# The output projection of a gated attention kernel from two half-precision parts, with the work around it moved

## What was changed

The output weights are loaded at the start of the first stage, scaled and split there into two half-precision parts by VectorE with the others (`wo_half`). In `attend` the normalised outputs are split into two half-precision parts (`o_half`) by GpSimd, for the last sequence by VectorE, and the projection makes three products of parts for each half of its contraction. In the first stage the terms are ordered anew: queries are completed with their low parts, then keys, then values. The maxima are turned in slot 3 of a half-step, not 2; projected tiles are made in slots 9, 13, 17, 21, 25, 29, 33 and 41; the store of the output and the loads of residual and gate come in half-step 5, not 4.

```diff
@@ scale_projections
-                dve.wait_ge(proj_weights_in, 3 * 16)
-                for n, w in enumerate((wq, wk, wv)):
+                dve.wait_ge(proj_weights_in, 4 * 16)
+                for n, w in enumerate((wq, wk, wv, wo)):
...
-                weights = ((wq, wq_half), (wk, wk_half), (wv, wv_half))
+                weights = ((wq, wq_half), (wk, wk_half), (wv, wv_half), (wo, wo_half))
@@ project_chunk
-                for last in range(2):
-                    rows, weights = (xn_high, xn_low)[last], (0,) if last else (0, 1)
-                    if last:
+                terms = [(xn_high, 0), (xn_high, 1), (xn_low, 0)]
+                for part in (terms[:2], terms[2:]):
+                    if part[0][0] is xn_low:
                         pe.wait_ge(xn_low_done, KD * (n + 1))
                     for r in range(2):
...
-                            for a in weights:
+                            for rows, a in part:
                                 ins = pe.matmul(psum[:, bank], wq_half[:, a, k, r * P:(r + 1) * P], rows[:, sub, k],
...
+                for w_parts, bank in ((wk_half, PROJ[2][0]), (wv_half, V_BANK)):
+                    for k in range(KD):
+                        for n_term, (rows, a) in enumerate(terms):
+                            for s in range(2):
+                                ins = pe.matmul(psum[s * KV:(s + 1) * KV, bank, 0:HALF], w_parts[:, a, k],
+                                                rows[:, sub, k, s * HALF:(s + 1) * HALF],
+                                                start=(k == 0 and n_term == 0), stop=(k == KD - 1 and n_term == 2))
+                    ins.then_inc(proj_done, 1)
@@ first stage, tensor
-            pe.wait_ge(proj_weights_scaled, 9)
+            pe.wait_ge(proj_weights_scaled, 11)
@@ attend
-    TURN_KT = 2
-    PROJECT = {5 + 3 * n: (n // QT, n % QT) for n in range(KT)}
+    TURN_KT = 3
+    PROJECT = {s: (n // QT, n % QT) for n, s in enumerate((9, 13, 17, 21, 25, 29, 33, 41))}
@@ sync
-            sp.dma_start(wo[:], w_o.rearrange("(k p) n -> p k n", p=P)).then_inc(wo_in, 16)
...
-                        if hs == HALF_STEPS // 2:
+                        if hs == HALF_STEPS // 2 + 1:
@@ tensor, project
-                for k in range(2):
-                    ins = pe.matmul(psum[:, use % S_BANKS, 0:dim], o_norm_t[:, hq, k, t * P:(t + 1) * P], wo[:, k],
-                                    start=(k == 0), stop=(k == 1))
+                products = [(o_half[:, hq, o, k, t * P:(t + 1) * P], wo_half[:, w, k])
+                            for k in range(2) for o, w in ((0, 0), (0, 1), (1, 0))]
+                for n, (lhs, rhs) in enumerate(products):
+                    ins = pe.matmul(psum[:, use % S_BANKS, 0:dim], lhs, rhs, start=(n == 0), stop=(n == len(products) - 1))
...
-            pe.wait_ge(wo_in, 16)
@@ scalar, read_projection
-                nc.scalar.copy(y_b[:, tile], psum[:, use % S_BANKS, 0:dim]).then_inc(s_read, 1)
+                nc.scalar.activation(y_b[:, tile], psum[:, use % S_BANKS, 0:dim], ACT.Copy, scale=y_scale[:, 0:1]).then_inc(s_read, 1)
@@ vector: last_normalise does the three operations below for the last sequence
@@ gpsimd, normalise
+                done = HALVES * b + half + 1
-                nc.gpsimd.tensor_tensor(o_norm_t[:, half], o_b[:, half], inv_wide[:, half], ALU.mult).then_inc(norm_done, 1)
+                nc.gpsimd.tensor_tensor(o_b[:, half], o_b[:, half], inv_wide[:, half], ALU.mult).then_inc(o_scaled, 1)
+                pool.wait_ge(o_scaled, done)
+                nc.gpsimd.tensor_copy(o_half[:, half, 0], o_b[:, half]).then_inc(o_high, 1)
+                pool.wait_ge(o_high, done)
+                nc.gpsimd.tensor_tensor(o_half[:, half, 1], o_b[:, half], o_half[:, half, 0], ALU.subtract).then_inc(norm_done, 1)
...
-                    if b and s == 2:
+                    if b and s == 3:
                         normalise(b - 1, 0)
```

More of the change, by code:

```diff
@@ L173, in first_reductions, with project @@
                 self.reduce_max(dve, unit // self.UNITS, unit % self.UNITS, unit, use)
-def project(nc, psum, ident, maxima, x, w_q, w_k, w_v, w_gate_t, w_up_t, w_down_t, q_parts, k_parts, v_out, gate_out):
+def project(nc, psum, ident, maxima, x, w_q, w_k, w_v, w_o, wo_half, y_scale, w_gate_t, w_up_t, w_down_t, q_parts, k_parts,
+            v_out, gate_out):
     tokens, dim = x.shape
@@ L204, in project @@
     W_TOP = 2.0 ** 13
+    V_TOP = 2.0 ** 6
     assert (dim * EXACT) * WEIGHT_SCALE * (dim * EXACT) * H_SCALE < 65504
-    assert dim ** 0.5 * XN_SCALE < 65504
+    assert dim ** 0.5 * XN_SCALE < 65504 and 2 * dim * V_TOP < 65504
     assert 2 * KV == P and KD == 2 and CHUNKS % 2 == 0 and CHUNKS >= 4 and T * KV <= BANK
@@ L228, in project @@
         wv_half = sb("wv_half", [P, 2, KD, KV], F16)
+        wo = sb("wo", [P, KD, dim])
         w_int = sb("w_int", [P, 3, KD * hidden], I32)
@@ L250, in project @@
         parts = sb("parts", [P, 3, 2, BANK], F16)
[L251 to L257, removed]
+        tops = sb("tops", [P, 4])
+        tops_wide = sb("tops_wide", [P, 4, P])
+        tops_power = sb("tops_power", [P, 4])
+        tops_back = sb("tops_back", [P, 4])
+        unscale = sb("unscale", [P, 2])
+        tops_all = sb("tops_all", [P, 4])
+        tops_safe = sb("tops_safe", [P, 4])
         roots = sb("roots", [P, 2])
@@ L368, in _ @@
             sp.dma_start(wv[:], w_v.rearrange("(k p) n -> p k n", p=P)).then_inc(proj_weights_in, 16)
+            sp.dma_start(wo[:], w_o.rearrange("(k p) n -> p k n", p=P)).then_inc(proj_weights_in, 16)
             for dst, w in zip(views(w_int), (w_gate_t, w_up_t, w_down_t)):
@@ L425, in scale_projections @@
                 dve.wait_ge(tops_step, 1)
-                nc.vector.tensor_copy(tops_wide[:], tops[:].unsqueeze(2).to_broadcast([P, 3, P])).then_inc(tops_step, 1)
+                nc.vector.tensor_copy(tops_wide[:], tops[:].unsqueeze(2).to_broadcast([P, 4, P])).then_inc(tops_step, 1)
                 dve.wait_ge(tops_turned, 1)
-                nc.vector.tensor_reduce(tops_all[:], psum[:, 6, 0:3 * P].rearrange("p (w n) -> p w n", w=3), AX.X,
+                nc.vector.tensor_reduce(tops_all[:], psum[:, 6].rearrange("p (w n) -> p w n", w=4), AX.X,
                                         ALU.max).then_inc(tops_step, 1)
@@ L442, in scale_projections @@
                 for n, (w, w_parts) in enumerate(weights):
-                    dve.wait_ge(proj_weights_scaled, 3 + n)
+                    dve.wait_ge(proj_weights_scaled, 4 + n)
                     nc.vector.tensor_copy(w_parts[:, 0], w[:]).then_inc(proj_weights_scaled, 1)
                 for n, (w, w_parts) in enumerate(weights):
-                    dve.wait_ge(proj_weights_scaled, 6 + n)
+                    dve.wait_ge(proj_weights_scaled, 8 + n)
                     nc.vector.tensor_tensor(w_parts[:, 1], w[:], w_parts[:, 0], ALU.subtract).then_inc(proj_weights_scaled, 1)
@@ L458, in scale_projections @@
                                             1.0 / (W_TOP * XN_SCALE), ALU.mult, ALU.mult).then_inc(unscale_known, 1)
-                nc.vector.tensor_scalar(unscale[:, 2:3], tops_power[:, 2:3], 1.0 / (W_TOP * XN_SCALE), None,
+                nc.vector.tensor_scalar(y_scale[:], tops_power[:, 3:4], tops_power[:, 2:3], 1.0 / (W_TOP * V_TOP), ALU.mult,
                                         ALU.mult).then_inc(unscale_known, 1)
@@ L567, in project_chunk @@
                         bank = PROJ[r][0]
-                        if not last:
+                        if part[0][0] is xn_high:
                             pe.wait_ge(gate_done, 2 * (n - 2) + r + 1 + gate0)
                         for k in range(KD):
-                            for a in weights:
+                            for rows, a in part:
                                 ins = pe.matmul(psum[:, bank], wq_half[:, a, k, r * P:(r + 1) * P], rows[:, sub, k],
-                                                start=(not last and k == 0 and a == 0), stop=(last == 1 and k == KD - 1))
-                        if last:
+                                                start=(rows is xn_high and a == 0 and k == 0),
+                                                stop=(rows is xn_low and k == KD - 1))
+                        if part[0][0] is xn_low:
                             ins.then_inc(proj_done, 1)
[L576 to L584, removed]
+                for w_parts, bank in ((wk_half, PROJ[2][0]), (wv_half, V_BANK)):
[6 more added lines that the diff above has]
+                    ins.then_inc(proj_done, 1)
             def turn_v(n):
@@ L654, in _ @@
             pe.wait_ge(tops_step, 2)
-            for n in range(3):
+            for n in range(4):
                 ins = pe.transpose(psum[:, 6, n * P:(n + 1) * P], tops_wide[:, n], ident[:])
             ins.then_inc(tops_turned, 1)
-            pe.wait_ge(proj_weights_scaled, 9)
+            pe.wait_ge(proj_weights_scaled, 11)
             project_chunk(0, 0)
@@ L695, in copy_projections @@
```

(33 more changed lines are left out.)

## The computation

```python
# x: (16, 1024, 256), 16 heads of 16 in 4 groups, hidden 768, integer feed-forward weights
xn = layernorm(x)
q, k, v = xn @ Wq, xn @ Wk, xn @ Wv          # k, v: 4 groups, each for 4 heads
weights = softmax(q @ k.T / 4)               # per head, 1024 x 1024
s = (weights @ v) @ Wo
h = silu(xn @ w_gate.T / 127) * (xn @ w_up.T / 127)
g = silu(h @ w_down.T / 127)
out = x + s * g
```

## Baseline

| | us |
|---|---|
| median of 3 executions | 3299.25 (3298.69 to 3300.59) |
| the profiled execution, time / span | 3298.63 / 3296.8 |
| busy TensorE / VectorE / ScalarE / GpSimd | 3156.5 / 2777.4 / 2593.7 / 697.6 |
| output projection (L965), 512 instructions, busy | 146.6 |
| at the start, VectorE on `wq` (128x512): reduce, scale, cast, subtract | 0.68, 0.49, 0.43, 0.69 |
| from the first normalisation to the first product of the gate stage | 9.78 to 38.34 |
| GpSimd normalisation of one half (L1098) | 2.34 |

### Its profile

One profiled execution on the slowest core, in us unless ns is written; L12 is line 12 of the kernel. 1 busy time (PEld: TensorE's weight loads), 2 busy tenths in 40 slices (PEclk: granted clock), 3 DMA queues, 4 the chain that ended last, 5 costly groups with the idle time before them and its releaser, 6 DMA issues.

```text
span 3296.8 us, 75617 instructions
## 1 busy us (share of the span) xinstructions
PE 3156.5 (96%) x29764; PEld 1093.1 (33%) x29764; DVE 2777.4 (84%) x3011; ACT 2593.7 (79%) x5025; POOL 697.6 (21%) x903
## 2 busy tenths in 40 slices
PE   6999999988999999999999999999999999999997
PEld 3555555551222222222222222222222222222222
DVE  6555555559999999989999999999999999899992
ACT  2443444436989898989899999999998989898986
POOL 3544455430020202020101111110102020202012
PEclk9999999997999999999999999999999999999999
DMA  2222222231222222323242322222222222232321
GB/s 93 82 89 89 80 84 81 89 99 29 73 69 86 61 90 56 95 54 104 51 105 68 84 78 67 81 67 83 71 82 67 88 60 88 57 95 54 103 56 66
DMA packets 323492, 253.62 MB, mean 77 GB/s; under 512 B 126848, under 2 KB 283776, under 8 KB 323200
## 3 DMA queue, kind: packets, MB, share of 16 engines
q1 hardware_dynamic: 323200, 249.56, 27.7%
HBM read 155.06 MB, written 93.32 MB: 75 GB/s over the span
## 4 chain that ended last, share of the span: by engine, by line
PE 65%; ACT 10%; issue 2%; DMA 0%; POOL 0%; DVE 0%; ACTq 0%; POOLq 0%; SPq 0%
PE psum L946 31%; PE psum L933 18%; PE psum L123 11%; ACT probs L1040 8%; PE psum L965 4%; ACT o_sum L1015 2%; PE psum L956 1%; DMA inv_wide<-inverses 0%; DMA inverses<-inv_b 0%; DMA wo<-w_o 0%; DVE minus_max L152 0%; POOL o_norm_t L1098 0%; POOL y_b L1105 0%; DMA sum_b<-outputs 0%; ACTq L1039 0%
## 5 line engine op out<-in xcount | busy, mean ns | idle before, releaser
L152 DVE TENSOR_REDUCE minus_max<-psum 128x1 f32<-128x1024 f32 x2048 | 2351.0, 1214 | 143.5 <-PE psum L123 116.0
L1040 ACT ACTIVATE probs<-psum 128x512 f32<-128x512 f32 x4096 | 2193.9, 597 | 192.7 <-PE psum L933 121.4
L946 PE MATMUL psum<-probs,v_ones 128*32 128x256 f32 x16384 | 1309.4, 391 | 50.3 <-ACT o_sum L1015 50.3
L933 PE MATMUL psum<-q_stack,k_stack 50*128 50x512 f16 x4096 | 1250.0, 383 | 4.7 <-DMA wo<-w_o 4.7
L123 PE MATMUL psum<-k_stack,q_stack 48*128 48x512 f16 x4096 | 1225.4, 386 | 15.4 <-DVE minus_max L152 14.3
L946 PEld LDWEIGHTS psum<-probs,v_ones 128*32 128x32 f32 x16384 | 327.6, 108 | 848.0 <-issue 427.8
L933 PEld LDWEIGHTS psum<-q_stack,k_stack 50*128 50x128 f16 x4096 | 252.5, 94 | 865.5 <-ACT probs L1040 738.4
L1089 POOL CAST max_parts<-max_turned 16x128 f16<-16x128 f32 x127 | 35.5, 280 | 1644.5 <-ACT max_turned L1024 1644.5
L597 PE MATMUL psum<-xn_high,w_half 128*128 128x512 f16 x768 | 292.9, 381 | 9.6 <-issue 9.6
L468 DVE SCALAR_TENSOR_TENSOR h_t<-psum,silu_gate 128x512 f32<-128x512 f32 x192 | 132.7, 691 | 197.2 <-ACT silu_gate L707 197.2
L597 PE MATMUL psum<-xn_low,w_half 128*128 128x512 f16 x768 | 292.7, 381 | 0.0
(11 more groups left out here) (94 smaller groups left out, 1471.9 us busy)
## 6 DMA issues: line engine op xcount, KB each, us to landing
q_stack<-q_parts SPq DMA_DIRECT2D x768, 64.0 KB, 2.6
outputs<-o_sum SPq DMA_DIRECT2D x128, 256.0 KB, 2.0
x_t<-x SPq DMA_DIRECT2D x32, 512.0 KB, 4.1
q_parts<-parts SPq DMA_DIRECT2D x64, 256.0 KB, 2.3
gate_rows<-gate_t SPq DMA_DIRECT2D x32, 512.0 KB, 3.1
x_b<-x SPq DMA_DIRECT2D x16, 1024.0 KB, 7.8
gate_b<-gate_rows SPq DMA_DIRECT2D x16, 1024.0 KB, 10.7
o_b<-outputs SPq DMA_DIRECT2D x64, 256.0 KB
```

Source lines behind the costliest of these rows:

```text
L152: self.nc.vector.tensor_reduce(self.minus_max[:, half, unit:unit + 1], self.psum[:, bank:bank + 2].rearrange("p a n -> p (a n)"), AX.X, AL ...
L933: pe.matmul(psum[:, use % S_BANKS], maxima.k_stack[rows, g, kt * P:(kt + 1) * P], maxima.q_stack[rows, g, half, HEAD_AT[j]], start=True, s ...
L946: ins = pe.matmul(psum[32 * j:32 * j + 32, O_BANK, queries], maxima.v_ones[:, g, kt], probs[:, kt % NR, HEAD_AT[j], queries], start=(kt == ...
L1040: nc.scalar.activation(probs[:, kt % NR, j], psum[:, use % S_BANKS], ACT.Exp, scale=SCORE_SCALE).then_inc(s_read, 1)
```

## Timing with the edit

The edit saved 2.3% of the run time.

The changed kernel takes 3224.93 us (median of four, 3223.57 to 3225.77) against 3298.97 us in the same rounds: a ratio of 0.9774, 95% interval 0.9758 to 0.9791, 74 us less. The profiled execution has a span of 3223.7 us, 73.1 us under that of before.

A forecast was written before the change was run, and what follows sets the result against it. TensorE was taken to set the pace in the attention stage, without waiting for VectorE. Terms 47 + 23 + 5 - 3 = 72 us off, a few us taken back for tiles meeting ScalarE's copy, gave 3229 us, range 3213 to 3252.

The forecast's parts named there:

- cheaper projections: Attention loop, output projection: each projected tile takes 0.39 us less on TensorE, 47 us for the 120 tiles inside the loop.
- completing the queries first: Gate stage: VectorE's low parts come about 1 us earlier, removing some 0.75 us in each of 31 chunks, 23 us.
- the two starts: Output weights: their load no longer holds the first scores, 4.7 us off; preparing them at the start adds about 3 us.
- a few us given back: Attention loop: five of eight tiles now meet ScalarE's copy of the output sums, expected to cost a few us.
- The tile: Output projection: 1.06 us before; afterwards six half-precision products 0.11 to 0.12 us apart, 0.67 us, so 0.39 us less.
- the wait that was named: Gate stage: TensorE's next work, after the last value product at about 207.7, starts at 208.50, behind VectorE's low parts.
- The low half of the next chunk: Gate stage: GpSimd has it ready by the time the queries are completed first; no separate size given.
- GpSimd's longer normalisation: Attention loop: three steps on GpSimd, some 6 us, start six slots ahead of their use and are hidden.
- The load of the output weights: Before the first scores: the load no longer holds them, 4.7 us off.
- Preparing the output weights at the start: Start of the kernel: adds about 3 us on VectorE.
- the end: Last sequence: three-step normalisation on VectorE replaces one GpSimd multiply of 2.34 us; counted as nothing.
- The rival: Attention loop: 1 MB transfers in half-step 5 delay maxima 5 us per sequence, 80 us, about 3307 us; slower had chance 0.04.

## Review

### Why the prediction was right in its time and where its terms were off

The prediction said 3229 us, 3213 to 3252, as 47 us from cheaper projections, 23 us from completing the queries first, 5 less 3 us at the two starts, and a few us given back where tiles meet ScalarE's copy of the output sums. The kernel went from 3298.97 to 3224.93 us. The time was right, and in part by luck: the products were put 12 us too high, the places a few us below nothing where they brought 14.5.

A sequence has 64 slots, in 8 half-steps of 8; a tile is one of the eight pieces of the output projection that TensorE makes in a sequence, and TensorE's period is the time from the start of one group of weighted values to the next, two in a slot.

**The main cause** is TensorE's time in the attention loop, which fell by 49.2 us of the 73.1 us that the span lost, from the first to the last exponential 2496.9 to 2447.7 us. 34.7 us of it are the cheaper products: with the two-part projection alone, the rest at the old places but for the first tile in slot 6, not 5, the loop took 2462.2 us. The other 14.5 us are the moved places: with them alone, in full precision, it took 2482.4 us. The two make the 49.2.

**The tile was mis-sized.** The prediction took 1.06 us for a tile of before, start to the start of the next work, and 0.67 for one of after, six products 0.11 us apart. The first holds the step from the last product to other work, the second does not. The traces show both: six products that last 0.83 us in all, each 0.28, start (0.83 - 0.28) / 5 = 0.11 us apart, and the next work starts at 0.76 us, 0.2 after the last of them. A tile saved 0.30 us, 36 us over 120 tiles, and 35 measured, not 47. The Trainium skill, "FP8 and Floating Point Precision", section "TensorE Precision Notes", has a true FP32 product as four passes through the array. An estimate by that rule: three half-precision products in its place save a quarter of the array's time. The trace agrees in direction, with 0.30 of 1.06 us saved, 28%, step to the next work included.

**Completing the queries first** removed the wait that was named: with this alone the first stage is 24.8 us shorter, 0.80 us in each of 31 chunks, against 0.75 forecast. ScalarE and VectorE make the queries' parts while TensorE works on keys and values, so the down product (`h @ w_down`) no longer waits for its bank. That wait was 18.0 us in all, 0.58 in each chunk, and not 0.75; the prediction counted part of the ordinary step from the values to the next work as wait. Over 6 us more came from elsewhere in the chunk's projections, most likely because TensorE now makes queries, keys and values once each and not in two rounds. So the size of this term is partly luck too. The low half of the next chunk was ready in time, as forecast.

**The places were given the wrong sign.** The prediction took a few us back because five of eight tiles meet ScalarE's copy of the output sums. The runs show the reverse. (One tile of eight, that of slot 17, met the copy before the change too.) Once in each half-step TensorE may not start the next weighted values until ScalarE has copied the last ones, 0.59 us. With no tile ahead of it ScalarE comes to that copy late, straight from its exponentials, and TensorE's period is 1.59 us, not 1.11. With a tile ahead ScalarE has caught up and idles 0.50 us before the copy, and the period is 1.44. With the eight tiles moved off these slots the kernel took 3235.57 us, 10.6 more. With the new places alone, four more tiles meet the copy in each sequence, and TensorE's waits for it fell by 9.6 us (50.3 to 40.7). Another 3.9 us of the 14.5 have a second cause: at the old places the tile of slot 26 shared its slot with the turn of the maxima and TensorE waited 0.26 us for an exponential there, in each of 15 sequences; the new places have no such slot and no such wait. The later turn is a condition and no gain of its own: it costs 0.23 us in slot 2 as in slot 3 where no tile is ahead of the copy, but 0.36 in slot 2 behind a copy and a tile, and with the turn put back to slot 2 the changed kernel took 3232.67 us, 7.7 more. VectorE, busy 965 of the 1000 us from 1000 to 2000, did not take the gain back: TensorE's waits for it stayed (14.3 us before, 14.5 after).

**GpSimd's longer normalisation** (multiply, cast and subtract) was called hidden, and at the new places it is. It is hidden because of them: with the two-part projection at the old places, the first tile in slot 5, its three operations (2.35, 1.04 and 2.13 us) held TensorE for 0.77 us in every sequence, 11.5 us in all, and moving that one tile to slot 6 brought 12.3 us (3278.07 to 3265.78). So the two parts of the change are worth more together than alone.

**The small terms.** The load of the output weights had held the first scores for 4.7 us. Without it they still waited 2.3 us for ScalarE's queue, which had been hidden behind it, so the term was 2.4. Preparing the output weights at the start cost 2.4 us, not 3, and the end 0.9, not nothing: VectorE's three operations of 1.22, 0.69 and 1.23 us stand for one of 2.34 on GpSimd.

**The rival**, maxima held up by 5 us behind the moved 1 MB transfers in every sequence, did not come: in the changed kernel TensorE waits for the maxima's transfer once, 1.3 us.

These close the 73.1 us: 24.8 (order) + 34.7 (products) + 14.5 (places) less 0.9 at the end, and the two starts even, make 73.1. Of the 14.5 us, 13.5 are in the two kinds of wait above. How far the later residual loads by themselves add or take was not run apart; they are in the 14.5 us.

### What to carry to other kernels

Price an operation by the distance from its first start to the start of the next work, in both versions; the steps inside a run of products leave out the step to what follows. Where two engines pace each other and one has a periodic extra task (here a 0.59 us copy), try the other engine's extra work right ahead of it, so that the first has caught up when the task comes due; here that saved 0.15 us each time. Look also for slots in which two extra tasks meet: here a tile and a turn in one slot cost a wait of 0.26 us. When a helper's chain gets longer, check that its consumer still comes after it, and before a wait is booked as a gain, ask what else would have ended at nearly the same time.

### What the runs showed of the hardware

VectorE's reductions out of PSUM keep their mean of 1214 ns, before and after, though GpSimd's busy time rose from 697.6 to 788.0 us. The Trainium skill, "SBUF — State Buffer", section "Who interferes with whom", has reductions of this kind never contend with GpSimd, but casts able to. The trace agrees: the same cast of 128x512 on VectorE takes 0.43 us alone and 1.14 to 1.15 where it starts 0.3 us into a GpSimd subtraction. In the lines below it ends at 432.28, 0.27 us after the subtraction.

```profile
430.85 1.16 POOL L526 TENSOR_TENSOR h_low<-h_t,h_high 128x512 f16<-128x512 f32 x1
431.14 1.14 DVE L475 CAST h_high<-h_t 128x512 f16<-128x512 f32 x1
```
